# Expert routing by pairwise comparison and rank, alternating row groups for the maxima, and another order of steps

### Which function is being tuned?

```python
x = layernorm(x + attention_A(x))            # full softmax, rotary positions; no weight on the norm
y = x + attention_B(ln(x) * ln1)             # causal
# router: top 2 of 8 experts per token
probs = softmax(ln(y) * ln2 @ router_w)
rw, sel = top_k(probs, 2); rw = rw / rw.sum(-1)
h = gelu(xf @ w1[e])                         # every expert, 128 -> 256
y_all = h @ w2[e]                            # 256 -> 128
out = layernorm(x1 + y + sum(y_all[sel] * rw))
```

### What does the change do?

The routing used to find the largest logit, then the largest of the rest, in two rounds on VectorE that read the logits from PSUM; ties went to the lower expert number by the table `order`. Now ScalarE copies the logits to SBUF. VectorE subtracts every logit from every other (8 x 8 per token), compares with a table of ties, and sums: the rank of each expert. GpSimd raises e to each of the 8 differences from the maximum instead of one, and VectorE keeps those of rank 0 and 1, sums them and divides. The step `logits` goes over to ScalarE, and a step `rank` is added on VectorE and GpSimd. Consecutive `max` chunks now use different pairs of row groups (pair `c % 2` in place of `c % 4 // 2`). The whole ORDER is new; of its 32 lines the first and the last are shown.

```diff
 CHUNKS = QUADS * 2
 BANK = 512
 NF = E * F // P
-CONSTS = 2 + E + 2
+CONSTS = 2 + 2
 HALF = H // 2
 UPS = 4
 MSCALE = 64.0
...
 ORDER = """
...
-A in 0 | W split 0 | A split 0 | W split 1 | A qk 0 0 | A in 1 | A qk 0 1 | A qk 1 0 | A in 2 | W vals 0 | W load 0
-A qk 1 1 | A in 3 | W vals 1 | W split 2 | W bias 0 | A max 0 0 | W busy 0 | W vals 2 | A max 0 1 | A max 0 2
-W busy 1 | A qk 2 0 | A v 0 | A qk 2 1 | A max 0 3 | A pack 0 | A v 1 | A split 1 | W load 1 | A v 2 | A pack 1
...
-B ot 1 | B exp 3 0 | M route 0 | B mt 3 1 | B pv 2 2 | B pv 2 3 | B exp 3 1 | B exp 3 2 | B ut 2 | B exp 3 3
-B proj 1 | B exp 3 4 | B z 1 | B pv 3 0 | B ot 2 | B exp 3 5 | B exp 3 6 | B exp 3 7 | B proj 2 | M up 0 0
-B pv 3 1 | M in 1 | B pv 3 2 | M up 0 1 | B z 2 | B pv 3 3 | M up 0 2 | B ut 3 | M logits 1 | M up 0 3 | B ot 3
-M in 2 | M up 1 0 | B proj 3 | M up 1 1 | M logits 2 | B z 3 | M up 1 2 | M up 1 3 | M down 0 0 | M in 3
-M down 0 1 | M up 2 0 | M route 1 | M logits 3 | M route 2 | M up 2 1 | M up 2 2 | M down 1 0 | M up 2 3
-M down 1 1 | M up 3 0 | M up 3 1 | M up 3 2 | M route 3 | M down 2 0 | M up 3 3 | M down 2 1 | M out 0 | M out 1
-M down 3 0 | M down 3 1 | M out 2 | M end 0 | M rest 3 | M end 1 | M end 2 | M out 3 | M end 3
+W split 0 | W busy 0 | A pack 0 | A in 0 | W load 0 | W busy 1 | W split 1 | A qk 0 0 | W busy 2 | A in 1 | A qk 0 1
+A qk 1 0 | A qk 1 1 | W bias 0 | W split 2 | A in 2 | A v 0 | A in 3 | W load 1 | A max 0 0 | A max 0 1 | A max 0 2
+A split 0 | W busy 3 | A max 0 3 | A qk 2 0 | A pack 1 | A qk 2 1 | W busy 4 | A mt 0 0 | A max 0 4 | W busy 5
+A max 0 5 | W vals 0 | A v 1 | A exp 0 0 | A max 0 6 | W busy 6 | A max 0 7 | W load 2 | A v 2 | A exp 0 1
...
+B mt 3 0 | M in 0 | B exp 2 5 | B pv 2 0 | B max 3 6 | B exp 2 6 | B exp 2 7 | B pv 2 1 | B max 3 7 | M rank 0
+B exp 3 0 | M logits 0 | B exp 3 1 | B pv 2 2 | B mt 3 1 | B pv 2 3 | B ot 1 | B exp 3 2 | B exp 3 3 | B ut 2
+B proj 1 | B ot 2 | M route 0 | B z 1 | B exp 3 4 | B exp 3 5 | B pv 3 0 | B exp 3 6 | B exp 3 7 | B proj 2
+M up 0 0 | M in 1 | B pv 3 1 | B pv 3 2 | B z 2 | M up 0 1 | B pv 3 3 | M logits 1 | M up 0 2 | B ut 3 | M rank 1
+M in 2 | M up 0 3 | B ot 3 | M up 1 0 | B proj 3 | M up 1 1 | M rank 2 | M logits 2 | B z 3 | M up 1 2 | M down 0 0
+M down 0 1 | M in 3 | M up 1 3 | M up 2 0 | M rank 3 | M route 1 | M up 2 1 | M logits 3 | M up 2 2 | M down 1 0
+M up 2 3 | M down 1 1 | M up 3 0 | M route 2 | M up 3 1 | M up 3 2 | M route 3 | M up 3 3 | M down 2 0 | M down 2 1
+M out 0 | M out 1 | M down 3 0 | M down 3 1 | M end 0 | M out 2 | M end 1 | M rest 3 | M end 2 | M out 3 | M end 3
...
-           ("B", "ut"), ("A", "proj"), ("B", "proj"), ("M", "logits"), ("M", "down"), ("M", "rest"), ("W", "bias")}
-A_STEPS = {(s, k) for s in "AB" for k in ("v", "mt", "exp", "pv", "ot")} | {("M", "up")}
+           ("B", "ut"), ("A", "proj"), ("B", "proj"), ("M", "down"), ("M", "rest"), ("W", "bias")}
+A_STEPS = {(s, k) for s in "AB" for k in ("v", "mt", "exp", "pv", "ot")} | {("M", "logits"), ("M", "up")}
...
-        ec = sb("ec", [P, TILES])
-        order = sb("order", [P, TILES, E])
+        ec = sb("ec", [P, TILES, E])
+        ties = sb("ties", [P, E, E])
 
 
         xin = each("xin", [P, TILES, C])
...
         half_sum = sb("half_sum", [P, C])
-        best = sb("best", [P, 2, TILES])
-        eq = sb("eq", [P, TILES, E])
-        first = sb("first", [P, TILES])
-        sel = each("sel", [P, 2, TILES, E])
-        rest = sb("rest", [P, TILES, E])
-        diff = each("diff", [P, TILES])
-        ed = each("ed", [P, TILES])
-        den = sb("den", [P, TILES])
+        lg = each("lg", [P, TILES, E])
+        ahead = sb("ahead", [P, TILES * E, E])
+        rank = each("rank", [P, TILES, E])
+        best = sb("best", [P, TILES])
+        fall = each("fall", [P, TILES, E])
+        odds = each("odds", [P, TILES, E])
+        total = sb("total", [P, TILES])
         wts = sb("wts", [P, TILES])
-        gsel = sb("gsel", [P, TILES, E])
         gate = each("gate", [P, TILES, E])
 
...
             ("mask", ((masks[:, :], mask),)),
-            ("w1", ((rt_f[:, :], router), (lnw["M"][:, :], ln2))),
+            ("w1", ((rt_f[:, :], router), (lnw["M"][:, :], ln2), (ties[:, :, :], tie))),
             *(("w1", tuple((w1_f[i][:, cut(n, E * F // 2, W_PIECES)], w1[:, cut(W_PIECES * i + n, E * F, 2 * W_PIECES)]) for n in (k, k + 1)))
...
@@ -319,7 +317,7 @@
 
         def max_chunk(c):
 
-            return c // 4 * 2 + c % 2, c % 4 // 2
+            return c // 4 * 2 + c % 4 // 2, c % 2
 
         block = ctx.enter_context(nc.Block())
 
...
             pool.memset(halfc[:, :, :], -0.5).then_inc(consts, 1)
-            pool.memset(ec[:, :], float(np.e)).then_inc(consts, 1)
-            for e in range(E):
-                pool.memset(order[:, :, e:e + 1], float(E - e)).then_inc(consts, 1)
+            pool.memset(ec[:, :, :], float(np.e)).then_inc(consts, 1)
             pool.wait_ge(ident_made, 1)
 
             for s, step, *args in steps:
...
                     pool.wait_ge(x12_done, u + 1)
-                if step == "logits":
-                    pool.wait_ge(diff_done, u + 1)
-                    pool.tensor_tensor(ed[u][:, :], ec[:, :], diff[u][:, :], ALU.pow).then_inc(ed_done, 1)
+                if step == "rank":
+                    pool.wait_ge(ranked, u + 1)
+                    pool.tensor_tensor(odds[u][:, :, :], ec[:, :, :], fall[u][:, :, :], ALU.pow).then_inc(odds_done, 1)
                 if step == "down" and at != LAST_TILE:
                     i = args[1]
                     n = TILES * u + i
...
@@ -530,6 +526,8 @@
 
                         act.wait_ge(d_free, d_done(s, "ut", u - 1))
                     act.activation(ut[s][:, args[1] // 2, :], ps[:, 0:T], ACT.Copy).then_inc(a_free, 1)
+                if step == "logits":
+                    act.activation(lg[u][:, :, :], ps[:, 0:TILES * E].rearrange("p (t e) -> p t e", e=E), ACT.Copy).then_inc(a_free, 1)
                 if step == "ot":
                     act.activation(ot[u][:, :], ps[:, 0:T], ACT.Copy).then_inc(a_free, 1)
                 if step == "up":
...
 
-            def choose(n, src, u):
-
-                link(dve.tensor_reduce(best[:, n, :], src, AX.X, ALU.max))
-                if n == 1:
-                    dve.tensor_tensor(diff[u][:, :], best[:, 1, :], best[:, 0, :], ALU.subtract).then_inc(diff_done, 1)
-                for i in range(TILES):
-                    last = dve.scalar_tensor_tensor(eq[:, i, :], src[:, i, :], best[:, n, i:i + 1], order[:, i, :], ALU.is_ge, ALU.mult)
-                link(last)
-                link(dve.tensor_reduce(first[:, :], eq[:, :, :], AX.X, ALU.max))
-                link(dve.tensor_tensor(sel[u][:, n, :, :], eq[:, :, :], wide(first[:, :]), ALU.is_equal))
-
...
                     normalised(z, ya if s == "A" else x2, u, 1 if s == "A" else 0).then_inc(z_done[s], 1)
-                if step == "logits":
-                    logits = ps[:, 0:TILES * E].rearrange("p (t e) -> p t e", e=E)
+                if step == "rank":
+
+                    dve.wait_ge(a_free, a_done("M", "logits", u))
                     if u == 0:
-                        dve.wait_ge(consts, CONSTS)
-                    choose(0, logits, u)
-                    dve.scalar_tensor_tensor(rest[:, :, :], sel[u][:, 0, :, :], -3.0e38, logits, ALU.mult, ALU.add).then_inc(d_free, 1)
-                    dve.wait_ge(d_free, d_done("M", "logits", u))
-                    choose(1, rest[:, :, :], u)
+                        dve.wait_ge(loaded["w1"], loads_of["w1"])
+                    mine = lg[u][:, :, :].unsqueeze(3).to_broadcast([P, TILES, E, E])
+                    others = lg[u][:, :, :].unsqueeze(2).to_broadcast([P, TILES, E, E])
+                    dve.tensor_reduce(best[:, :], lg[u][:, :, :], AX.X, ALU.max)
+                    link(dve.tensor_tensor(ahead[:, :, :].rearrange("p (t e) o -> p t e o", e=E), others, mine, ALU.subtract))
+                    dve.tensor_tensor(fall[u][:, :, :], lg[u][:, :, :], wide(best[:, :]), ALU.subtract).then_inc(ranked, 1)
+                    link(dve.tensor_tensor(ahead[:, :, :].rearrange("p (t e) o -> p t e o", e=E), ahead[:, :, :].rearrange("p (t e) o -> p t e o", e=E),
+                                           ties[:, :, :].unsqueeze(1).to_broadcast([P, TILES, E, E]), ALU.is_ge))
+                    link(dve.tensor_reduce(rank[u][:, :, :].rearrange("p t e -> p (t e)"), ahead[:, :, :], AX.X, ALU.add))
                 if step == "route":
 
-                    dve.wait_ge(ed_done, u + 1)
-                    link(dve.tensor_scalar(den[:, :], ed[u][:, :], 1.0, W2_SCALE, ALU.add, ALU.mult))
-                    dve.reciprocal(wts[:, :], den[:, :])
-                    for i in range(TILES):
-                        last = dve.scalar_tensor_tensor(gsel[:, i, :], sel[u][:, 1, i, :], ed[u][:, i:i + 1], sel[u][:, 0, i, :], ALU.mult, ALU.add)
-                    link(last)
```

(47 more changed lines are left out.)

### What does the profiler show before the change?

One profiled execution on the slowest core, in us unless ns is written; L12 is line 12 of the kernel. 1 busy time (PEld: TensorE's weight loads), 2 busy tenths in 40 slices (PEclk: granted clock), 3 DMA queues, 4 the chain that ended last, 5 costly groups with the idle time before them and its releaser, 6 DMA issues.

```text
span 200.0 us, 5022 instructions; the slowest of 8 cores (197.2 to 200.0 us)
## 1 busy us (share of the span) xinstructions
PE 168.9 (84%) x2009; PEld 106.7 (53%) x2009; DVE 166.2 (83%) x325; ACT 115.6 (58%) x178; POOL 113.2 (57%) x157
## 2 busy tenths in 40 slices
PE   7758979989999999889989999999894999996400
PEld 4534644544454454443444445567694999896400
DVE  7795998899999988899588499765999597989594
ACT  2220354688598786955584576899992067860000
POOL 2299678002405003599192465785676697987962
PEclk9985999999999999997695799999998899999965
DMA  5620245004022504021020000000000000000002
GB/s 108 188 68 14 80 75 115 1 1 134 1 57 82 107 15 121 13 69 52 4 76 8 3 1 4 4 0 3 0 2 3 0 3 2 3 0 3 0 26 79
DMA packets 11945, 7.64 MB, mean 38 GB/s; under 512 B 1809, under 2 KB 11794, under 8 KB 11922
## 3 DMA queue, kind: packets, MB, share of 16 engines
q1 hardware_dynamic: 11634, 6.99, 13.5%
q10 hardware_dynamic: 288, 0.33, 0.9%
HBM read 3.58 MB, written 0.52 MB: 21 GB/s over the span
## 4 chain that ended last, share of the span: by engine, by line
PE 42%; DVE 32%; ACT 10%; issue 6%; POOL 4%; DMA 4%; SPq 1%; POOLq 0%; DVEq 0%; ACTq 0%
PE psum L668 12%; PE psum L550 7%; PE psum L624 6%; PE psum L652 5%; ACT pt L527 5%; PE psum L628 4%; DVE mx L828 4%; DVE hid L876 3%; POOL tmp L471 3%; DVE z L745 3%; DVE tmp L754 2%; DMA qk<-mt 2%; PE psum L577 2%; ACT hid_f L542 2%; PE psum L555 2%
## 5 line engine op out<-in xcount | busy, mean ns | idle before, releaser
L527 ACT ACTIVATE pt<-psum 128x1024 f32<-128x1024 f32 (+1 forms) x64 | 56.2, 916 | 15.1 <-PE psum L652 14.8
L825 DVE TENSOR_REDUCE mx<-psum 128x4 bf16<-128x1024 f32 x32 | 37.8, 1221 | 4.6 <-PE psum L624 4.5
L828 DVE TENSOR_REDUCE mx<-psum 128x6 bf16<-128x768 f32 x32 | 29.8, 955 | 7.0 <-PE psum L628 6.6
L668 PE MATMUL psum<-pt,v 128*32 128x256 f32 (+1 forms) x512 | 31.7, 373 | 0.0
L451 POOL TENSOR_TENSOR rstd<-ve,halfc 128x2 f32<-128x2 f32 (+1 forms) x11 | 10.0, 908 | 37.4 <-DVE ve L848 35.5
L440 POOL TENSOR_SCALAR_AFFINE_SELECT pt<-pt 128x512 f32<-128x512 f32 x32 | 21.7, 688 | 15.0 <-ACT pt L527 14.4
L624 PE MATMUL psum<-qk 31*128 31x256 f16 (+1 forms) x256 | 23.9, 273 | 2.8 <-DMA qk<-qs 1.1
L550 PE MATMUL psum<-w2s,hid 128*128 128x128 f16 x384 | 24.1, 226 | 2.2 <-DVE hid L876 1.9
L550 PEld LDWEIGHTS psum<-w2s,hid 128*128 128x128 f16 x384 | 23.4, 102 | 2.8 <-issue 2.1
L471 POOL TENSOR_TENSOR tmp<-tmp 128x512 f32<-128x512 f32 (+2 forms) x21 | 20.6, 980 | 5.8 <-DVE tmp L754 4.5
L550 PE MATMUL psum<-xs,w1s 128*128 128x256 f16 x192 | 22.9, 273 | 0.0
(11 more groups left out here) (114 smaller groups left out, 257.2 us busy)
## 6 DMA issues: line engine op xcount, KB each, us to landing
qk<-qs SPq DMA_DIRECT2D x24, 128.0 KB, 2.2
hid_f<-in_w SPq DMA_DIRECT2D x8, 128.0 KB, 3.1
tmp<-in_w SPq DMA_DIRECT2D x8, 128.0 KB, 3.0
xin<-in_x SPq DMA_DIRECT2D x4, 128.0 KB, 4.7
out<-z SPq DMA_DIRECT2D x3, 128.0 KB, 1.9
ropes<-in_rope SPq DMA_DIRECT2D x1, 256.0 KB, 4.9
qk<-mt SPq DMA_DIRECT2D x16, 4.0 KB
pt<-in_w_a ACTq DMA_DIRECT2D x1, 192.0 KB, 5.1
```

The lines of the kernel that those rows point to most:

```text
L527: act.activation(pt[pt_at[at] % PT_SLOTS][:, :, 0:n], src, ACT.Exp, scale=SCALE).then_inc(a_free, 1)
L668: last = pe.matmul(ps[32 * j:32 * j + 32, start:T], v[u][:, kt, 2 * (J * (q // 2) + j) + q % 2, :], probs, start=kt == 0 and q % 2 == 0, s ...
L825: dve.tensor_reduce(mx[u][:, 1:3, heads], ps[:, :].rearrange("p (h t n) -> p t h n", t=TILES, h=2), AX.X, ALU.max).then_inc(d_free, 1)
L828: dve.tensor_reduce(mx[u][:, :, heads], blocks, AX.X, ALU.max).then_inc(d_free, 1)
```

### How long did it take before?

| | |
|---|---|
| median of 3 runs | 202.88 us (202.0 to 203.97) |
| the profiled execution's own time | 201.77 us |
| its span on the slowest core (core 6) | 200.0 us |
| spans of the 8 cores | 197.2 to 200.0 us |
| TensorE products, busy | 168.9 us (84%) |
| VectorE busy | 166.2 us (83%) |
| ScalarE busy | 115.6 us (58%) |
| GpSimd busy | 113.2 us (57%) |
| chain that ended last | TensorE 42%, VectorE 32%, ScalarE 10%, issue 6% |

### What happened to the run time?

Change in run time: -2.8%.

| | before | after |
|---|---|---|
| median | 202.44 us (4 runs) | 196.95 us (195.92 to 197.73, 4 runs) |
| ratio | | 0.972, 95% interval 0.964 to 0.980 |
| the profiled execution's own time | 201.77 us | 197.73 us |
| its span on the slowest core | 200.0 us | 196.0 us |
| TensorE products, busy | 168.9 us | 160.5 us |

The kernel became 5.5 us faster. In some executions the cores of one die run at a lower granted clock and take longer; every ratio here leaves such executions out on both sides and compares with the kernel before on the same chip, so it can differ a little from the ratio of two medians.

The account below looks back on a forecast made before the run. VectorE's maxima were taken to pace attention, and three nearly full engines the last 60 us. From 202.9 us, 3 off for routing, 1 back for GpSimd's powers and 0.4 off for order gave 200.5 us, between 196.5 and 205.

Parts of the forecast that it names:

- VectorE's share of the routing: Last 60 us: about three quarters of VectorE's saved 4 us lie on the chain between the products, 3 us less time.
- given back by GpSimd: Expert stage: the longer powers on GpSimd return about 1 us through later sums and low halves.
- 0.4 us for the whole order: All stages: the new order moves each a little, either way; counted as 0.4 us less.
- The saving on VectorE: Routing on VectorE: 3.1 us per unit before, 2.0 us in the new form; four units give 4 to 4.5 us.
- The power on GpSimd: Routing: 16 elements take about 2.3 us, 1.5 us more per unit, 6 us in all; GpSimd had 6.3 us idle.
- The alternation of row groups: Attention stages: removes no instruction, can only shrink TensorE's latency before a maximum; given nothing but spread.
- its way to the other side: Last stage: powers queue ahead of low halves, GpSimd limits, first maxima start later; 205.5 us; slower by over 1%: chance 0.2.

### Why was the prediction right on the side and wrong on the reason?

The prediction was 200.5 us, between 196.5 and 205. The measured 196.95 us lies just inside, on the side that was forecast. The gain was more than twice the forecast (5.5 against 1.9 us from the measured 202.4, 2.4 from the 202.9 that it started from), and it has another cause. That the side came out is luck: the forecast lived on 3 us less for VectorE's share of the routing, with 1 us given back by GpSimd, and these two together were worth nothing.

**The main cause is the new order of the attention steps.** Put into the old kernel up to the last exponentials, with the old expert stage, old routing and old row groups, it gave 193.8 us, 0.960 of the time before (0.955 to 0.964). It ends the exponentials 7.6 us earlier (122.9 against 130.5 us on the median core) and keeps TensorE at full clock: before, every core spent 6.8 us or more at half clock within the stretch from 92 to 116 us, afterwards none did. The larger part is not the clock: 4.3 of the 7.6 us are there at the first maximum of stage B, at 63.2 us, well ahead of that stretch. What the order shortens is VectorE's wait for the products before its maxima, 4.6 to 6.2 us over the cores where it was 9.9 to 12.9, with the maxima themselves as long as before. The prediction counted 0.4 us for the whole order. That is the step that failed. It looked at instructions added and removed, of which the order has none, and not at the pauses and the clock, although the page before showed clock slices of 7, 6, 9, 5 and 7 tenths where all else between 20 and 150 us was at full clock.

The whole new order with the old routing gave 0.971 (0.968 to 0.974) where ScalarE's copy of the logits stayed, and 0.986 (0.981 to 0.991) without the copy, on another chip. The two traces agree within 0.3 us at every stage, so whether the copy or the chip makes this difference is open.

**Of the clock, about 1% hangs on one filler group.** With the six filler products near 79 us taken out of the new kernel it took 198.5 us, against 196.3 with only the old row groups put back and 196.5 with only the old choice of experts, all on the same chip, and five cores fell to half clock for 6.8 us at about 80 us; these five spanned 194.3 to 196.2 us and the other three 192.6 to 193.8. VectorE worked 4.9 of 7 us in the stretch, where it had worked 6.8. The group alone is not enough: moved to the like place in the old order it left seven cores with their half-clock stretch and gave 201.1 us, 0.4% less than before (ratio 0.996, 0.992 to 1.000). The Trainium skill says in "TensorE: Matmul & The Clock Gate", section "HAM oscillation — how this bites in real kernels", that waits of TensorE let its clock be halved, so that the work after a wait starts slow. The traces agree in part: the stretch at 104 us in the kernel before followed a pause of 1.19 us, and the one at 80 us appeared when pauses of 0.31 and 0.21 us were left uncovered ahead of one of 0.77; but with the fillers in place the same 0.76 us and one of 1.02 us at 83 us were followed by no such stretch.

**The rest of the attention's gain is not divided further.** The new order's head (first 40 us) with the old rest behind it gave 202.0 us, no gain that can be measured, although the third unit's first maximum came 4.1 us earlier: two of eight cores fell to half clock for 10.2 us at about 44 us, one of them was the slowest, and the slowest core sets the time. The median core did span less, 196.2 us against 198.4. So the new order works as a whole, and which pairs of neighbours in it matter is open.

**The saving on VectorE was sized about right:** 4 to 4.5 us were forecast, and the routing's instructions fell from 18.3 us in the kernel before to 15.0, or from 19.4 to 15.0 with the order of steps held fixed. Both sides were larger than the forecast's 12.4 and 8.0. **Its share of the path was wrong:** three quarters of it, 3 us, were to shorten the time. With the old choice of experts put back into the new kernel it took 196.5 us, within half a microsecond of 197.0; with the old row groups in both and on one chip it was 196.4 with the old choice and 196.3 with the new. The saving was worth nothing that these runs can measure.

**The power on GpSimd was under-sized:** 3.2 us for 16 elements per row, not 2.3, and 9.7 us more in all instead of 6. The two rows that the forecast started from, 750 ns for 2 elements and 1034 for 4, differ by 142 ns per element, which makes 2.7 us; the 2.3 used the lower end of a rate of 0.1 to 0.14 us, and no row shows that lower end. The forecast that it would hold up the low halves of the up products came true: ScalarE waited 9.2 us for them in place of 1.8 us, and 5.7 us less for VectorE's. The two changes of the routing cancel. The prediction had charged 1 us for this against a gain of 3.

**The alternation of row groups was priced right, at nothing.** With it undone the kernel took 196.3 us, and VectorE's wait before the maxima stayed at 5.3 us.

**The side that the prediction did not see is that the new expert stage is slower.** It needs 67.6 us from the first up product's activation to the last landing, against 65.2 before, and no less with the old choice of experts (68.8). With the old order of that stage behind the new attention it took 65.2 us, and in the old kernel with the whole new order and no copy of the logits 68.0 (medians of the cores). So it is the order of the stage that costs 2.4 to 2.8 us; which steps of it is open. The prediction sought the gain exactly where the kernel lost time. It did name GpSimd as the limit of this stage as its way to the other side, but with the wrong price (205.5 us, which lies outside its own range), since the stage is as long with the short powers.

### What carries over to other kernels?

When a change bundles a small edit of operations with a rewritten order, price the order by itself: compare where each stage begins in both traces and look at the slices of granted clock, before any sum of instructions. Work taken off one of two nearly full engines was worth nothing here, where its counterpart went to the other and both release the same buffers. Six filler products paid for themselves at one place of one order and not at the like place of another, so try them again after each change of the order; and an order that wins in one stage (attention, 4%) can carry a loss in another, so cut the lists at a point where the same steps are done and try the halves crosswise.

### What did the runs show of the hardware?

GpSimd's power costs by element: 655 ns for one element per row, 750 for 2, 1034 for 4 and 3175 for 16 (means; those of 16 lay between 2.9 and 4.0 us), so 140 to 180 ns for each element beyond two. An elementwise sum of 128 elements per row took 456 ns on the same engine.

Some short VectorE instructions end when a GpSimd one does. This is the gate of one unit on VectorE in the kernel after (timeline, slowest core):

```profile
156.38 1.92 DVE L861 TENSOR_TENSOR gate<-odds,wts 128x16 f32<-128x16 f32 x1
```

A low half on GpSimd ran from 156.14 for 2.13 us. The gate ends at 158.30 us, the low half at 158.27; a subtraction of the same shape took 0.18 us at 142.82. The Trainium skill names in "GPSIMD Engine Reference", section "1. Specifications", interfaces to SBUF that GpSimd shares with VectorE, with contention where VectorE has two inputs in SBUF; the rows agree. Most of what the new routing took on VectorE above its shortest times lies beside GpSimd's work. The shortest time that each of its ten instructions took adds up to 2.0 us per unit; the four units took 15.0 us, 3.7 each. Of the 7.0 us above the shortest times 6.9 fell on instructions that ran beside one of GpSimd, and 4.2 to 6.2 on those that ended within 0.1 us of it (seven of the eight cores; on the eighth it was 11.3 us in all).

A half-clock stretch does not hit all cores alike. In one execution of the kernel with the new head and the old rest the cores' spans went from 194.8 to 199.7 us with the same program, and their mean clocks from 0.934 to 0.901. The slowest core had run at half clock for 10.2 us from 44 us on, the fastest not at all there.
